# Five token chunks of 1, 2, 2, 2, 1 tiles instead of four of two, with other PSUM banks and a shorter router

**Profiler page.** The page is one execution under the profiler, slowest core; times in us unless marked ns, Lnnn a source line. Parts: engine busy times, 40 slices in busy tenths (PEclk is TensorE's granted clock), DMA queues, the critical chain, the costliest instruction groups (busy, mean ns, idle before and its releaser), DMA issues.

```text
span 123.6 us, 2043 instructions
## 1 busy us (share of the span) xinstructions
PE 109.2 (88%) x602; PEld 77.2 (62%) x602; DVE 84.3 (68%) x316; ACT 72.4 (59%) x151; POOL 42.8 (35%) x50
## 2 busy tenths in 40 slices
PE   7885997989999999699999979999999997489851
PEld 5562664344667887367978747879757775257620
DVE  0069759979889979997999999746976453422001
ACT  0520284486652976855988895889575766362160
POOL 2045594706875403977210296010202100204000
PEclk9998599999999999999999999999999999855999
DMA  3689990000000000000000100000100000100001
GB/s 78 195 327 361 285 220 27 0 0 3 0 5 0 3 0 0 0 5 3 0 0 0 42 5 3 0 0 3 48 0 0 3 0 0 42 5 0 0 0 42
DMA packets 5435, 5.27 MB, mean 43 GB/s; under 512 B 1056, under 2 KB 4512, under 8 KB 5360
## 3 DMA queue, kind: packets, MB, share of 16 engines
q1 hardware_dynamic: 4560, 4.27, 12.6%
q10 hardware_dynamic: 864, 0.86, 2.1%
HBM read 4.61 MB, written 0.52 MB: 42 GB/s over the span
## 4 chain that ended last, share of the span: by engine, by line
PE 73%; DMA 8%; ACT 6%; DVE 6%; issue 3%; ACTq 1%; DVEq 0%
PE psY L1308 13%; PE psG L1259 11%; PE psU L1272 9%; DMA w_kv<-in_ctx_kv 8%; PE psL L1362 6%; PE psG L1131 4%; PE psC L1292 4%; PE psA L1234 2%; PE psL L1368 2%; PE psL L1347 2%; PE psL L1149 2%; PE psA L1246 2%; PE psL L1203 2%; PE psL L1208 1%; PE psL L1377 1%
## 5 line engine op out<-in xcount | busy, mean ns | idle before, releaser
L1259 PE MATMUL psG<-xnTB,w_gate 128*128 128x256 f32 x64 | 17.4, 394 | 0.0
L1308 PE MATMUL psY<-w_down,hid 128*128 128x128 f32 x128 | 17.1, 280 | 0.0
L1272 PE MATMUL psU<-xnTB,w_up 128*128 128x256 f32 x64 | 16.9, 387 | 0.0
L1308 PEld LDWEIGHTS psY<-w_down,hid 128*128 128x128 f32 x128 | 15.5, 191 | 1.7 <-issue 1.4
L580 DVE TENSOR_TENSOR glu<-gated,psU 128x512 f32<-128x512 f32 x16 | 10.9, 681 | 4.2 <-PE psU L1272 4.1
L994 ACT ACTIVATE gated<-psG 128x512 f32<-128x512 f32 x16 | 9.5, 594 | 6.3 <-PE psG L1259 6.2
L1259 PEld LDWEIGHTS psG<-xnTB,w_gate 128*128 128x128 f32 x64 | 11.0, 190 | 3.4 <-issue 2.2
L237 POOL TENSOR_TENSOR prod<-attn,kv 128x1024 f32<-128x1024 f32 x4 | 9.4, 2360 | 10.3 <-DVE attn L420 10.3
L588 DVE TENSOR_TENSOR hid<-glu,psC 128x512 f32<-128x512 f32 x16 | 10.9, 681 | 2.8 <-PE psC L1292 2.7
L280 POOL TENSOR_TENSOR rstdC<-mvC,neg_half 128x2 f32<-128x2 f32 x4 | 2.8, 696 | 28.2 <-DVE mvC L379 28.2
L1272 PEld LDWEIGHTS psU<-xnTB,w_up 128*128 128x128 f32 x64 | 11.3, 190 | 1.7 <-issue 0.4
(11 more groups left out here) (163 smaller groups left out, 217.2 us busy)
## 6 DMA issues: line engine op xcount, KB each, us to landing
X<-in_x SPq DMA_DIRECT2D x4, 128.0 KB, 6.7
w_gate<-in_experts_in SPq DMA_DIRECT2D x1, 512.0 KB, 8.2
w_up<-in_experts_in SPq DMA_DIRECT2D x1, 512.0 KB, 10.1
w_down<-in_experts_out SPq DMA_DIRECT2D x1, 512.0 KB, 9.8
ctxM<-in_ctx_m SPq DMA_DIRECT2D x1, 512.0 KB, 7.4
out<-X SPq DMA_DIRECT2D x4, 128.0 KB, 1.8
w_head<-in_head SPq DMA_DIRECT2D x1, 384.0 KB, 6.7
w_kv<-in_ctx_kv ACTq DMA_DIRECT2D x1, 384.0 KB, 10.4
```

The source lines that it names most:

```text
L1259: ins = T.matmul(psG[:, q * CT:(q + 1) * CT], w_gate[:, pair * P:(pair + 1) * P], xnT["B"][:], start=True, stop=True)
L1272: ins = T.matmul(psU[:, q * CT:(q + 1) * CT], w_up[:, pair * P:(pair + 1) * P], xnT["B"][:], start=True, stop=True)
L1308: ins = T.matmul(psY[:, t * D:(t + 1) * D], hid[:, k % 2, q * CT + t * P:q * CT + (t + 1) * P], w_down[:, 2 * k + q, :], start=first, stop ...
```

**Old kernel.**

| | before |
|---|---|
| median of 3 runs | 124.18 us (123.36 to 127.07) |
| the profiled execution: its time, its span | 125.41 us, 123.6 us |
| busy TensorE, VectorE, ScalarE, Pool | 109.2, 84.3, 72.4, 42.8 us |
| of TensorE's time, products of zeros (28 records) | 10.8 us |
| TensorE busy from 20 to 100 us | 77.0 of 80 us |
| TensorE busy from 105 to 110 us, from 115 to 123.6 us | 2.6 of 5 us, 4.0 of 8.6 us |
| function-table loads of ScalarE | 19, 1.28 us each |
| read from memory, written | 4.61 MB, 0.52 MB |

**Computes.**

```python
# A: attention of 16 heads, 8 channels each, within one token: an 8 x 8 matrix over channels
qk = einsum('blih,bljh->blij', Q, K) / sqrt(8)
valued = einsum('blij,bljh->blih', softmax(qk), V)        # then @ Wo.T
# B: 16 experts, inner width 64; 2 of 4 groups (by their two best scores), then 4 experts
scores = sigmoid(xf @ router_weight.T); s_choice = scores + router_bias
out = sum over e of combine[:, e] * ((silu(xf @ w_gate[e].T) * (xf @ w_up[e].T)) @ w_down[e].T)
# C: context attention within each sequence of 64 tokens
align = softmax(einsum('bld,bmd->blm', ix @ W.T + b, iother @ W.T + b)); out = align @ iother
# D: feed-forward 128 -> 32 -> 512 -> 32 -> 128
H = gelu((x @ U1) @ V1 + b1); out = (H @ U2) @ V2 + b2
# the model
x = x + tanh(g_xattn[0]) * A(layernorm(x), ctx)
x = x + tanh(g_ffn[0])   * B(layernorm(x))
x = x + tanh(g_xattn[1]) * C(layernorm(x), ctx)
x = x + tanh(g_ffn[1])   * D(layernorm(x))
```

**Modification.** The chunks are of 1, 2, 2, 2 and 1 tiles; an expert step takes four expert pairs where a chunk has one tile, so that its products are still 512 columns wide. Stage C keeps to psL0 and stage D to psL1; D computes its four quarters in two halves, the second half in the bank of the first, except in the last chunk, where it goes to psL0. The router has 13 counted operations instead of 20, and the cutting of the scores into three bf16 pieces moves from VectorE to Pool, as does, in the third and fourth chunk, a first folding of the score products of the second tile. The loads are put in another order, and so is the list of every engine. The diff is cut to its core; the index arithmetic that follows from the chunk sizes is left out.

```diff
-TILES = 2
+SIZES = (1, 2, 2, 2, 1)
+CHUNKS = len(SIZES)
+TILES = max(SIZES)
 CT = TILES * P
-CHUNKS = TOKENS // CT
-ALL_TILES = CHUNKS * TILES
+FIRST = tuple(accumulate(SIZES, initial=0))
...
-STEPS = EXPERT_PAIRS // 2
+PER_STEP = tuple(4 // n for n in SIZES)
+STEPS = tuple(EXPERT_PAIRS // n for n in PER_STEP)
+STEP0 = tuple(accumulate(STEPS, initial=0))
+W = tuple(n * P for n in SIZES)
+FOLD = (2, 3)
+FOLDS = tuple(sum(n in FOLD for n in range(c)) for c in range(CHUNKS + 1))
+LAST = CHUNKS - 1
+TWO = tuple(sum(n == 2 for n in SIZES[:c]) for c in range(CHUNKS + 1))
 ROUTED_SCALE = 2.5
...
-ROUTER_OPS = 20
+ROUTER_OPS = 13
...
+        kvP = (psL0[:, 0:2 * D], psL1[:], psY[:], psC[:], psL0[:, 2 * D:4 * D])
+        def ffP(h, c):
+            return psL0 if h == 1 and c == LAST else psL1
...
-            sp.dma_start(w_head[:, 0:XT0 + CT], head[:, 0:XT0 + CT]).then_inc(s_head[0], 16)
-            sp.dma_start(X[:, 0:TILES, :], xv[:, 0:TILES, :]).then_inc(s_x[0], 16)
-            sp.dma_start(w_head[:, XT0 + CT:], head[:, XT0 + CT:]).then_inc(s_head[1], 16)
+            sp.dma_start(w_head[:, 0:XT0 + W[0]], head[:, 0:XT0 + W[0]]).then_inc(s_head[0], 16)
+            sp.dma_start(X[:, 0:FIRST[1], :], xv[:, 0:FIRST[1], :]).then_inc(s_x[0], 16)
+            sp.dma_start(w_head[:, XT0 + W[0]:], head[:, XT0 + W[0]:]).then_inc(s_head[1], 16)
+            sp.dma_start(w_late[:], late).then_inc(s_late, 16)
+            sp.dma_start(v1_s[:], v1).then_inc(s_v1, 16)
...
+            def attn_fold(c):
+                pool.wait_ge(s_prod1, TWO[c + 1])
+                if FOLDS[c] >= 1:
+                    pool.wait_ge(s_score, FIRST[c])
+                p = prod[:, 1, :].rearrange("p (a h) -> p a h", h=HEADS)
+                nc.gpsimd.tensor_tensor(folded[:].rearrange("p (a h) -> p a h", h=HEADS // 2), p[:, :, 0:HEADS // 2],
+                                        p[:, :, HEADS // 2:], ALU.add).then_inc(s_folded, 1)
...
+            def score_pieces(c):
+                n = SIZES[c]
+                score, rest = by_tile(r_score[:, 0:n * EXPERTS]), by_tile(r_rest[:, 0:n * EXPERTS])
+                high, middle, low = (score_parts[:, 0:n, i, :] for i in range(PARTS))
+                pool.wait_ge(s_router, ROUTER_OPS * c + 2)
+                if c >= 1:
+                    pool.wait_ge(s_parts, c)
+                nc.gpsimd.tensor_copy(high, score).then_inc(s_high, 1)
+                pool.wait_ge(s_high, c + 1)
+                nc.gpsimd.tensor_tensor(rest, score, high, ALU.subtract).then_inc(s_middle, 1)
+                nc.gpsimd.tensor_tensor(middle, score, high, ALU.subtract).then_inc(s_middle, 1)
+                pool.wait_ge(s_middle, 2 * (c + 1))
+                nc.gpsimd.tensor_tensor(low, rest, middle, ALU.subtract).then_inc(s_low, 1)
 
...
             def b_choice_scores(c):
                 after(c, 2)
-                V.tensor_tensor(by_tile(r_choice[:]), by_tile(r_score[:]),
-                                bias_r[:].unsqueeze(1).to_broadcast([P, TILES, EXPERTS]), ALU.add).then_inc(s_router, 1)
+                V.tensor_tensor(r_choice[:, 0:SIZES[c] * GROUPS], by_group(r_score[:, 0:SIZES[c] * EXPERTS]).unsqueeze(2).to_broadcast([P, SIZES[c] * GROUPS, 2, PER_GROUP]),
+                                bias_r[:, 0:SIZES[c] * GROUPS], ALU.add).then_inc(s_router, 1)
 
             def b_pair_sums(c):
                 after(c, 3)
-                ch = by_group(r_choice[:])
-                V.tensor_tensor(r_pairs[:, :, 0:3], ch[:, :, 0:3], ch[:, :, 1:4], ALU.add).then_inc(s_router, 1)
-                V.tensor_tensor(r_pairs[:, :, 3:5], ch[:, :, 0:2], ch[:, :, 2:4], ALU.add).then_inc(s_router, 1)
-                V.tensor_tensor(r_pairs[:, :, 5:6], ch[:, :, 0:1], ch[:, :, 3:4], ALU.add).then_inc(s_router, 1)
+                first = r_choice[:, 0:SIZES[c] * GROUPS, 0, :].unsqueeze(2).to_broadcast([P, SIZES[c] * GROUPS, 2, PER_GROUP])
+                ch = r_choice[:, 0:SIZES[c] * GROUPS]
+                second = bass.AP(ch.tensor, ch.offset + 1, [list(ch.ap[0]), [2 * PER_GROUP, SIZES[c] * GROUPS], [1, 2], [1, PER_GROUP]])
+                V.tensor_tensor(r_pairs[:, 0:SIZES[c] * GROUPS], first, second, ALU.add).then_inc(s_router, 1)
 
             def b_group_scores(c):
-                after(c, 6)
...
+                V.tensor_scalar(r_pen[:, 0:SIZES[c] * GROUPS], r_rank[:, 0:SIZES[c] * GROUPS], float(TOP_GROUPS), MASKED, ALU.is_ge, ALU.mult).then_inc(s_router, 1)
...
+                after(c, 12)
+                V.memset(r_top[:, 0:SIZES[c], TOP_K:8], ABSENT).then_inc(s_router, 1)
...
             def b_chosen_parts(c):
-                after(c, 20)
+                dve.wait_ge(s_marked, FIRST[c + 1])
                 dve.wait_ge(s_low, c + 1)
                 if c >= 1:
                     dve.wait_ge(s_combP, c)
-                V.tensor_tensor(r_parts[:], score_parts[:],
-                                by_tile(r_chosen[:]).unsqueeze(2).to_broadcast([P, TILES, PARTS, EXPERTS]),
-                                ALU.mult).then_inc(s_parts, 1)
+                for t in range(SIZES[c]):
+                    marked = r_marked[:, t * EXPERTS:(t + 1) * EXPERTS].unsqueeze(1).to_broadcast([P, PARTS, EXPERTS])
+                    ins = V.scalar_tensor_tensor(r_parts[:, t, :, :], marked, TAKEN, score_parts[:, t, :, :],
+                                                 ALU.is_equal, ALU.mult)
+                ins.then_inc(s_parts, 1)
+
+            def b_chosen_scores(c):
+                dve.wait_ge(s_marked, FIRST[c + 1])
+                V.scalar_tensor_tensor(r_weight[:, 0:SIZES[c] * EXPERTS], r_marked[:, 0:SIZES[c] * EXPERTS], TAKEN, r_score[:, 0:SIZES[c] * EXPERTS],
+                                       ALU.is_equal, ALU.mult).then_inc(s_picked, 1)
 
...
             def c_pT(c):
-                pe.wait_ge(s_probs, TILES * (c + 1))
-                if c >= 1:
-                    pe.wait_ge(s_qT, c)
-                for t in range(TILES):
-                    ins = T.transpose(psL1[0:SEQ, t * P:(t + 1) * P], probs[:, t, :], ident)
+                for t in range(SIZES[c]):
+                    pe.wait_ge(s_probs, FIRST[c] + t + 1)
+                    ins = T.transpose(psL0[0:SEQ, t * P:(t + 1) * P], probs[:, t, :], ident)
                 ins.then_inc(s_probsP, 1)
...
             def d_xnT(c):
-                pe.wait_ge(s_xs["D"], TILES * (c + 1))
-                for t in range(TILES):
+                if c >= 1:
+                    pe.wait_ge(s_x4, c)
+                for t in range(SIZES[c]):
+                    pe.wait_ge(s_xs["D"], FIRST[c] + t + 1)
                     ins = T.transpose(psL1[:, t * P:(t + 1) * P], xs["D"][:, t * D:(t + 1) * D], ident)
                 ins.then_inc(s_xnP["D"], 1)
 
-            def d_ff(c):
+            def d_ff(h, c):
                 pe.wait_ge(s_xnT["D"], c + 1)
-                pe.wait_ge(s_align, c + 1)
-                for f in range(FF_CHUNKS):
-                    ps = psL1 if f < 2 else psL0
-                    T.matmul(ps[:, (f % 2) * CT:(f % 2 + 1) * CT], w_ff[:, f * P:(f + 1) * P], xnT["D"][:],
-                             start=True, stop=True).then_inc(s_ffP, 1)
-
-            def d_q(c):
-                pe.wait_ge(s_ff, FF_CHUNKS * (c + 1))
-                for f in range(FF_CHUNKS):
-                    ins = T.matmul(psL1[f * RANK:(f + 1) * RANK, 0:CT], L("u2")[:, f * RANK:(f + 1) * RANK], ff[:, f, :],
+                if h == 1 and c < LAST:
+                    pe.wait_ge(s_ff, FF_CHUNKS * c + 2)
+                for f in (2 * h, 2 * h + 1):
+                    ins = T.matmul(ffP(h, c)[:, (f % 2) * CT:(f % 2) * CT + W[c]], w_ff[:, f * P:(f + 1) * P],
+                                   xnT["D"][:, 0:W[c]], start=True, stop=True)
+                ins.then_inc(s_ffP, 2)
+
+            def d_q(h, c):
+                pe.wait_ge(s_ff, FF_CHUNKS * c + (2 * (h + 1) if c == LAST else FF_CHUNKS))
+                for f in (2 * h, 2 * h + 1):
+                    ins = T.matmul(psL1[f * RANK:(f + 1) * RANK, 0:W[c]], L("u2")[:, f * RANK:(f + 1) * RANK], ff[:, f, 0:W[c]],
...
+            b_down(0, 4)
+            c_pT(3)
+            b_spread(1, 4)
+            d_ff(0, 2)
+            c_av(3)
+            b_down(1, 4)
+            warm_tail(0)
+            d_ff(1, 2)
+            c_xT(4)
+            d_q(0, 2)
+            d_q(1, 2)
+            c_scores(4)
             d_v2(2)
-            c_xT(3)
-            warm_tail(0)
-            c_scores(3)
-            c_pT(3)
-            c_av(3)
+            d_xnT(3)
+            d_ff(0, 3)
+            c_pT(4)
             warm_tail(1)
             warm_tail(2)
+            d_ff(1, 3)
+            c_av(4)
             warm_tail(3)
+            d_q(0, 3)
+            d_q(1, 3)
             warm_tail(4)
+            d_v2(3)
+            d_xnT(4)
             warm_tail(5)
+            d_ff(0, 4)
+            d_ff(1, 4)
+            d_q(0, 4)
+            d_q(1, 4)
+            d_v2(4)
             warm_tail(6)
```

(162 more changed lines are left out.)

945 lines of the change are left out of this document (442 added, 503 removed).

**After the run.** Run time went up by 3.5%.

The changed kernel takes 128.05 us (median of 4, 127.79 to 128.54) against 124.94 us; the ratio is 1.035, 95% interval 1.027 to 1.043. It is slower, where I had forecast 118.3 us and a range of 114.5 to 122.5. Executions of one and the same kernel differ by some microseconds here, with the mean clock that TensorE was granted in them.

A forecast was written before the change was run, and what follows sets the result against it. TensorE's work was taken to bound the kernel from 20 to 100 us, with waits at both ends. The sum was 123.6 - 4 - 3.4 - 1 + 2.5 = 117.7 us of span, 118.3 us timed, range 114.5 to 122.5.

The forecast's parts named there:

- the smaller first load and one tile on VectorE alone give perhaps 1 us: At the kernel's start: a smaller first load and a one-tile first chunk on VectorE were to save perhaps 1 us.
- The 19.4 us of tail: Kernel before, after the last expert output at 104.2 us: one chunk's attention, zero products, feed-forward and store, read as latency.
- New gaps, 2.5 us: Cost of about 2.5 us: one more chunk's dependent small operations, and more function-table loads among the activations.
- 16 instead of 19.4 us: Tail behind the last expert output: estimated at 16 us against 19.4 before, so 3.4 us less.
- Moving feed-forward work behind the last expert: Feed-forward of the third and fourth chunks fills the tail, taking about 4 us of products from ahead of the last expert.
- the forecast 101.7: End of the last expert product, in us: the forecast span of 117.7 less a tail of 16.
- The shorter router and the pieces on Pool ... I give them nothing: They free VectorE, busy 84.3 us and so less than TensorE; no gain was counted for them by themselves.
- The rival I named: Serial one-bank feed-forward chunks pile up behind the last expert, 9 us instead of 6 each: near 128 us; slower given 0.10.
- The four parts of the tail: Tail estimates: 3.5 us to finish the third chunk, 6.3 for the fourth, 3.7 for the fifth, 2.2 for the store.
- two and a half tiles at 3.6 us for two: Feed-forward products moved behind the last expert: two and a half tiles, at 3.6 us per two-tile chunk, about 4 us.

**Why the prediction was wrong.**

**The main cause.** The change put the tanh of the gates early into ScalarE's list, while it waits for a load, b2_rows, that it doesn't need and that lands at 14.1 us. ScalarE stood still for 3.35 us, TensorE was idle from 13 to 15.3 us, and then ran at half clock (0.51) from 15.6 to 25.75 us, through the products on the weights. With the load of b2_rows on a semaphore of its own, and nothing else changed, the first gate product came at 24.0 instead of 30.2 us, and the kernel took 124.71 instead of 128.05 us, beside 124.86 us for the kernel before. That is the whole loss against the kernel before. The four executions lie between 122.2 and 127.13 us, so its size is rough; that the loss is gone holds in twelve more, with products of zeros in TensorE's later gaps besides: 124.08 us, ratio 0.995 (0.990 to 1.001).

**The step that failed: "the smaller first load and one tile on VectorE alone give perhaps 1 us".** I read the start from sizes of loads and counts of operations, not from the new order of ScalarE. The order was in the full diff: the tanh stands between the copies of keys. That it needs all three loads of one semaphore was in the kernel. Beside the same kernel without that wait, the start lost 6.2 us instead of giving 1. In the kernel before, the same wait stood behind the copy of the second chunk's keys, at 16.12 us, when the loads had landed, and cost nothing.

On such semaphores the Trainium skill, "DMA: Bandwidth & Descriptors", section "Why a DMA increments its semaphore by 16 and not by 1", says to give each load in flight a semaphore of its own, for the sake of right data. Here the wait was for the full count, and what it cost was time: 3.35 us in the trace.

**The clock was not a term of my sum.** Five products of zeros in the idle 2.3 us, with the stall left in, kept the clock full and brought the first gate product from 30.2 to 26.7 us: 3.5 of the 6.2 us are the half clock, 2.7 the stall. The time fell by 1.1 us only, to 126.93 us, because half clock came again from 52 us on. The kernel before has half clock as well, and the mean granted clock is 0.959 in the profiled executions of both kernels. Before, it falls from 11.8 to 15 us, where it costs 1.0 us behind the load of w_kv, and into the tail (0.59 from 110 to 115 us), where products of zeros hold up the last feed-forward by nearly 2 us. Without these stretches the profiled spans would be about 120.7 us before and 122.7 us after (estimates: 123.6 - 1.0 - 1.9 and 126.2 - 3.5). So of the 6.2 us at the start the half clock is the larger part; but the kernel before pays nearly as much to the clock (2.9 us), and against it the 2.7 us of the stall are most of the loss, as far as these estimates go. The 19.4 us of tail that I took as the old chunk's latency held those 2 us too. With four more products of zeros that removed its first stretch, the kernel before still took 124.79 us, with half clock elsewhere (0.86 from 110 to 120 us). The Trainium skill, "TensorE: Matmul & The Clock Gate", section "Part 1: The HAM clock gate", says that throttled is the default and activity releases it; the traces agree at this gap, where 1.00 was kept with the gap filled and lost without (0.51). At shorter gaps it went both ways.

**"New gaps, 2.5 us"** was about right: TensorE's idle time from 30 to 60 us is 3.35 us, 1.08 before. The changed kernel kept its full clock there. But in the run with b2_rows on its own semaphore and nothing else changed, a half clock followed the gaps (0.66 from 50 to 60 us), and the span was 123.3 us where an execution at full clock had 120.4.

**"16 instead of 19.4 us" of tail**: 18.3 us. The third chunk's feed-forward takes 4.5 us behind the last expert product instead of 3.5, the fourth's 7.5 instead of 6.3, the fifth's 4.2 instead of 3.7, the store 2.0 instead of 2.2. In the fourth, a table load of 1.28 us stands ahead of the first GELU, and the second half waits in the same bank for it. A second bank brought the second GELU 1.0 us forward, and the chunk 0.4 us.

**Moving feed-forward work behind the last expert** did what was forecast: with b2_rows on its own semaphore, the last expert product ends at 104.9 us in the profiled execution, with a half clock on the way. With zeros in the gaps and a second bank for the fourth chunk besides, an execution at full clock throughout had it end at 101.9 us, against the forecast 101.7. The three terms in that figure (4 us of products moved, 1 us at the start, 2.5 us of gaps) were not measured apart, so the agreement doesn't show each of them, and the forecast reckoned from an execution with half clock in it.

**"The shorter router and the pieces on Pool ... I give them nothing"** undersold them, as far as it was tried: with pieces and folding back on VectorE the kernel took 131.99 us. That run had half clock in the same stretch, so the size is not theirs alone; the seven counted router operations fewer were not tried by themselves.

**The rival I named**, a pile-up of the feed-forward, gave nearly the right time, 128 us, by the wrong mechanism: the tail was 1.1 us shorter than before, not longer.

**Smaller slips in the sum.** The four parts of the tail add up to 15.7 us, called 16; two and a half tiles at 3.6 us for two are 4.5 us, called 4. And 118.3 us is only 0.6 above its span of 117.7, though the profiled executions took 1.8 us more than their spans (125.41 and 123.6, 128.02 and 126.2 us): by that, 119.5 us.

**What the change is worth without the stall.** With the load on its own semaphore and zeros in the gaps the ratio to the kernel before is 0.995 (0.990 to 1.001), with the second bank as well 0.988 (0.982 to 0.994). So about 6 us of forecast gain came to no more than one and a half. With the second bank, an execution at full clock throughout had a span of 119.9 us, 2.2 above the forecast 117.7, and 2.0 of that is the tail (18.0 us instead of 16). It took 121.69 us; the median is 123.26 us because most executions have half clock somewhere. Why a gap is followed by half clock in one execution and not in the next isn't settled.

**What to carry to other kernels.**

When the list of an in-order engine is changed, read for each wait that moves forward when its last input lands, all loads of its semaphore included; a load that isn't needed yet gets its own. Price an idle stretch of TensorE at the start with the clock behind it, which here cost more (3.5 us) than the stall (2.7 us). Filling the stretch with products of zeros is second best: it brought the time from 128.05 to 126.93 us, with half clock in another place, and taking the wait away brought it to 124.71 us. Products of zeros that stand ahead of real work cost time themselves once the clock is halved, as in the tail of the kernel before (nearly 2 us).

**What the runs showed of the hardware.**

In the profiled executions the half clock lasted 3.2 us behind one gap (kernel before, 11.8 to 15 us) and 10 us behind another (changed kernel, 15.6 to 25.75 us). Executions of one kernel (with the second bank) had mean granted clocks from 0.972 to 1.0 and times from 121.55 to 124.52 us, so a difference below 2% needs many of them. Gaps of less than a microsecond in a busy stretch were followed by half clock in some executions (0.66 from 50 to 60 us with b2_rows on its own semaphore) and in others not (1.00 from 30 to 60 us in the changed kernel, whose gaps there are as long). At the very start the granted clock reads 1.00, yet two records of the keys' product at 4.28 us take 0.96 us, as long as at half clock (four took 2.07 us at 13.05 us in the kernel before), and four at 6.34 us take 1.02 us.
